# Batch loop of a gated cross-attention layer: input statistics moved one batch further ahead, routing offsets taken into a matrix product, and new orders on TensorE and ScalarE

## The diff under test

VectorE takes the statistics of the input of batch b+3 at the end of step b, behind `choose`, where those of batch b+2 stood near the start. The sums of the second statistics go behind the reduction of the maximum. The region offsets of the experts, which were a VectorE addition, become a third matmul into the same product; the picked place is reduced straight into the row numbers. The maximum is folded to 256 columns before the last bank, and the last bank is then taken in two halves of 256. ScalarE does `normalize2` one step later, between the first exponentials, and takes `keep_tops` ahead of three of them. TensorE's single products move by one block of scores, and the weighted sum is cut after 8 and 17 chunks of 26 instead of 6 and 13.

```diff
@@ GpSimd step
-                if has(2):
-                    reciprocal_std(b + 2, par)
...
+                if has(3):
+                    reciprocal_std(b + 3, 1 - par)
@@ ScalarE step
                 if has(-1):
                     exponential_last(b - 1, 1 - par)
-                    for k in range(4):
-                        exponential(b - 1, 1 - par, k)
+                    exponential(b - 1, 1 - par, 0)
+                if has(-3):
+                    normalize2(b - 3, 1 - par)
                 if has(0):
                     keep_tops(b)
                 if has(-3):
                     keep_xn2(b - 3)
+                if has(-1):
+                    exponential(b - 1, 1 - par, 1)
+                    exponential(b - 1, 1 - par, 2)
                 if has(-2):
                     divide_o(b - 2)
                 if has(-1):
+                    exponential(b - 1, 1 - par, 3)
                     exponential(b - 1, 1 - par, 4)
...
-                if has(-2):
-                    normalize2(b - 2, par)
@@ VectorE
+            def fold_tops(b):
+                wait(dve, "max_step", STEPS * b + PAIRS - 2)
+                dve.tensor_tensor(tops_q[:, :], tops[:, 0:T * 128], tops[:, T * 128:], ALU.max).then_inc(S["max_step"], 1)
+
             def last_tops(b):
-                wait(dve, "max_step", PARTS * b + PAIRS - 1)
-                dve.tensor_tensor(tops_q[:, :], tops[:, 0:T * 128], tops[:, T * 128:], ALU.max).then_inc(S["max_step"], 1)
+                for c in range(2):
+                    block = ps_s[:, (PAIRS - 1) * BANK + c * T * 128:(PAIRS - 1) * BANK + (c + 1) * T * 128]
+                    if c == 0:
+                        wait(dve, "scores_done", PARTS * b + PAIRS)
+                    wait(dve, "max_step", STEPS * b + PAIRS - 1 + c)
+                    dve.tensor_tensor(tops_q[:, :], block, tops_q[:, :], ALU.max).then_inc(S["max_step"], 1)
...
-            def add_region(b):
+            def pick_place(b, par):
...
-                dve.tensor_tensor(place[:, :, :], ps_place, region_f[:, :, :], ALU.add).then_inc(S["place_step"], 1)
+                dve.tensor_tensor(place[:, :, :], ps_place, onehot[:, par, :, :], ALU.mult).then_inc(S["place_step"], 1)
 
             def find_place(b, half, par):
-                wait(dve, "place_step", 3 * b + 1)
-                dve.tensor_tensor(place[:, :, :], place[:, :, :], onehot[:, par, :, :], ALU.mult).then_inc(S["place_step"], 1)
-                wait(dve, "place_step", 3 * b + 2)
-                dve.tensor_reduce(row_f[:, :], place[:, :, :], AX.X, ALU.add).then_inc(S["place_step"], 1)
-                wait(dve, "place_step", 3 * b + 3)
+                dve.tensor_tensor(seen[:, 0, :], seen[:, 1, :], onehot[:, par, 1, :], ALU.add).then_inc(S["seen_step"], 1)
+                wait(dve, "place_step", b + 1)
                 wait(dve, scattered[par], 16 * T * half)
-                dve.tensor_copy(row_new[par][:, :], row_f[:, :]).then_inc(S["row_ready"], 1)
-                dve.tensor_tensor(seen[:, 0, :], seen[:, 1, :], onehot[:, par, 1, :], ALU.add).then_inc(S["seen_step"], 1)
...
+                dve.tensor_reduce(row_new[par][:, :], place[:, :, :], AX.X, ALU.max).then_inc(S["row_ready"], 1)
@@ VectorE step
-                if has(2):
-                    statistics(b + 2, par)
                 if has(0):
                     more_tops(b, 1)
+                    more_tops(b, 2)
                 if has(-3):
                     find_top(b - 3, 1 - par)
                 if has(-4):
-                    add_region(b - 4)
-                if has(0):
-                    more_tops(b, 2)
+                    pick_place(b - 4, par)
+                if has(0):
+                    more_tops(b, 3)
                 if has(-4):
                     find_place(b - 4, half - 2, par)
-                if has(0):
-                    more_tops(b, 3)
                 if has(-2):
                     result(b - 2)
                 if has(0):
                     more_tops(b, 4)
-                    more_tops(b, 5)
+                    fold_tops(b)
                     last_tops(b)
                 if has(-2):
-                    statistics2(b - 2, par)
+                    statistics2(b - 2)
                 if has(0):
                     negated_max(b)
+                if has(-2):
+                    statistics2_sums(b - 2, par)
                 if has(-3):
                     choose(b - 3, 1 - par)
...
+                if has(3):
+                    statistics(b + 3, 1 - par)
@@ TensorE
-                pe.matmul(flat(ps_place), ones[:, :], flat(seen[:, :, :]), start=True, stop=False)
+                pe.matmul(flat(ps_place), ones[:, :], flat(region_top[:, :, :]), start=True, stop=False)
+                pe.matmul(flat(ps_place), ones[:, :], flat(seen[:, :, :]), start=False, stop=False)
                 pe.matmul(flat(ps_place), before[:, :], flat(onehot[:, par, :, :]), start=False, stop=True).then_inc(S["places_done"], 1)
@@ TensorE step
-                    pe.wait_ge(S["less_done"], PARTS * B)
+                    pe.wait_ge(S["less_done"], PARTS * (B - 1) + 3)
                     gate(0, 0)
                     up(0, 0)
...
-                    weigh(b - 1, earlier, 1 - par, 0, range(0, 6))
+                    weigh(b - 1, earlier, 1 - par, 0, range(0, 8))
                 if has(0):
                     turn_max(b)
...
-                    weigh(b - 1, earlier, 1 - par, 0, range(6, KC))
+                    weigh(b - 1, earlier, 1 - par, 0, range(8, KC))
+                    weigh(b - 1, earlier, 1 - par, 1, range(0, 4))
                 if has(0):
                     spread(b)
...
-                    weigh(b - 1, earlier, 1 - par, 1, range(KC))
+                    weigh(b - 1, earlier, 1 - par, 1, range(4, KC))
```

More of the change, by code:

```diff
@@ L27, in flamingo_layer @@
     PARTS = PAIRS + 1
+    STEPS = PAIRS + 2
     A = D + 1
@@ L47, in flamingo_layer @@
     assert FIRST >= 4 and GROUPS - FIRST >= 2 and G * 128 == BANK and G == 2 * T and NJ > 3 * DEPTH
+    assert (E - 1) * REGION < 256
     assert KF == 2 * PAIRS and PAIRS == 6 and 0 < KR and 2 * T * 128 == BANK
@@ L117, in flamingo_layer @@
         region_i = sb("region_i", [128, T, E], I32)
-        region_f = sb("region_f", [128, T, E])
+        region_top = sb("region_top", [128, T, E], BF16)
         top = sb("top", [128, 2, T])
@@ L124, in flamingo_layer @@
         place = sb("place", [128, T, E])
-        row_f = sb("row_f", [128, T])
         row_new = [sb(f"row_new{i}", [128, T], U32) for i in range(2)]
@@ L188, in flamingo_layer @@
                  "veps2_ready rstd2_ready shift2_part shift2_ready xn2_ready xn2_turned xn2_new_ready xn2_hi_ready logits_done "
-                 "rank_ready top_ready route_step onehot_ready seen_step seen_ready places_done place_step row_ready numbered numbers_kept "
+                 "rank_ready top_ready route_step onehot_ready seen_step seen_ready region_clear places_done place_step row_ready numbered numbers_kept "
                  "e_top_ready score_ready xs_ready counted table_step table_ready "
@@ L479, in step @@
                     scale_rows(b - 4, half - 2, par)
-                if has(2):
-                    reciprocal_std(b + 2, par)
+                if starting(b):
+                    reciprocal_std(2, 0)
+                if type(b) is int and b == B + 1:
+                    reciprocal_std2(b - 2, par)
                 if has(-3):
@@ L487, in step @@
                     add_bias(b + 2)
-                if has(-2):
+                if has(-2) and (type(b) is not int or b <= B):
                     reciprocal_std2(b - 2, par)
+                if has(3):
+                    reciprocal_std(b + 3, 1 - par)
                 if splits(b):
@@ L555, in keep_tops @@
                 wait(act, "scores_done", PARTS * b + 1)
-                wait(act, "max_step", PARTS * (b - 1) + PAIRS)
+                wait(act, "max_step", STEPS * (b - 1) + PAIRS - 1)
                 act.activation(tops[:, :], ps_s[:, 0:BANK], ACT.Copy).then_inc(S["tops_kept"], 1)
@@ L651, in wide_silu @@
                 act.activation(silu_wide[c], ps_gate[c], ACT.Silu).then_inc(S["wide_silu"], 1)
+            normalize2(B - 2, 0)
             wide_silu(0, 0)
@@ L701, in _ @@
             dve.memset(seen[:, :, :], 0.0).then_inc(S["pad_ready"], 1)
+            dve.memset(region_top[:, :, :], 0.0).then_inc(S["region_clear"], 1)
             def statistics(b, par):
@@ L720, in more_tops @@
                 else:
-                    wait(dve, "max_step", PARTS * b + k - 1)
+                    wait(dve, "max_step", STEPS * b + k - 1)
                 dve.tensor_tensor(tops[:, :], ps_s[:, k * BANK:(k + 1) * BANK], tops[:, :], ALU.max).then_inc(S["max_step"], 1)
+            def fold_tops(b):
+                wait(dve, "max_step", STEPS * b + PAIRS - 2)
+                dve.tensor_tensor(tops_q[:, :], tops[:, 0:T * 128], tops[:, T * 128:], ALU.max).then_inc(S["max_step"], 1)
```

(76 more changed lines are left out.)

## The computation

```python
# x (16, 256, 128); ctx_1024 (16, 1601, 128); 8 experts, FF = 256; all float32
q = _layernorm(x) @ Wq.T + bq
k = ctx_1024 @ Wk.T
v = ctx_1024 @ Wv.T + bv
attn = softmax(q @ k.T / sqrt(128)) @ v @ Wo.T + bo        # by batch
x = x + tanh(g_xattn) * attn
h = _layernorm(x)                                          # 4096 tokens
logits = h @ router_w.T
e = argmax(logits); score = sigmoid(max(logits))
hs = h * score
moe = (silu(hs @ expert_gate[e]) * (hs @ expert_up[e])) @ expert_down[e]
sh = (silu(h @ shared_gate) * (h @ shared_up)) @ shared_down
return x + tanh(g_ffn) * (moe + sh)
```

## Baseline

| | before |
|---|---|
| median of 3 runs | 375.38 us (373.7 to 375.77) |
| profiled execution | 371.81 us, span 370.0 us |
| TensorE matmul | 342.3 us busy, 93% |
| VectorE | 264.6 us busy, 72% |
| ScalarE | 195.0 us busy, 53% |
| GpSimd | 176.1 us busy, 48% |
| chain that ended last | PE 55%, DVE 18%, issue 11%, ACT 7%, POOL 4% |

### Profiler output for the unedited kernel

One profiled execution on the slowest core, in us unless ns is written; L12 is line 12 of the kernel. 1 busy time (PEld: TensorE's weight loads), 2 busy tenths in 40 slices (PEclk: granted clock), 3 DMA queues, 4 the chain that ended last, 5 costly groups with the idle time before them and its releaser, 6 DMA issues.

```text
span 370.0 us, 8754 instructions
## 1 busy us (share of the span) xinstructions
PE 342.3 (93%) x2304; PEld 301.3 (81%) x2305; DVE 264.6 (72%) x788; ACT 195.0 (53%) x514; POOL 176.1 (48%) x312
## 2 busy tenths in 40 slices
PE   6888999999999999999999999988896999999995
PEld 5778899889888888888888888967775888888784
DVE  2767777887888888888888887762575666666445
ACT  2364586584764846648567476365130554555420
POOL 7411233555655556564565632424470365656640
PEclk9999999999999999999999999999699899999999
DMA  6970541733606426155162350303112232332175
GB/s 213 312 233 3 179 138 41 236 89 134 205 24 213 127 93 213 39 188 157 63 219 66 128 181 18 101 0 96 48 58 58 57 91 84 86 85 80 50 267 189
DMA packets 45612, 44.98 MB, mean 122 GB/s; under 512 B 3088, under 2 KB 40096, under 8 KB 45584
## 3 DMA queue, kind: packets, MB, share of 16 engines
q1 hardware_dynamic: 43312, 39.97, 34.8%
q0 software_dynamic: 2272, 4.67, 3.8%
HBM read 36.87 MB, written 7.76 MB: 121 GB/s over the span
## 4 chain that ended last, share of the span: by engine, by line
PE 55%; DVE 18%; issue 11%; ACT 7%; POOL 4%; DMA 2%; SPq 1%; DVEq 1%; ACTq 1%; POOLq 0%
PE ps_o L1106 12%; PE ps_s L1070 12%; DVE tops L722 5%; PE ps_s L1348 5%; PE ps_s L1320 3%; DVE tops_q L726 3%; PE ps_s L1322 3%; PE ps_s L1321 3%; PE ps_s L1335 2%; PE ps_q L1149 2%; DVE probs_t_all L744 2%; ACT probs_t_all L552 2%; POOL rstd L424 1%; PE ps_s L1155 1%; PE ps_q L1088 1%
## 5 line engine op out<-in xcount | busy, mean ns | idle before, releaser
L1070 PE MATMUL ps_s<-q_t,ctx_raw 128*128 128x256 f32 x384 | 100.6, 383 | 1.4 <-ACT q_t L529 1.1
L1106 PE MATMUL ps_o<-ctx_rows_all,probs_t_all 128*128 128x129 f32 (+1 forms) x832 | 100.4, 274 | 0.0
L1106 PEld LDWEIGHTS ps_o<-ctx_rows_all,probs_t_all 128*128 128x128 f32 (+1 forms) x832 | 97.8, 191 | 1.8 <-issue 0.3
L1070 PEld LDWEIGHTS ps_s<-q_t,ctx_raw 128*128 128x128 f32 x384 | 66.3, 190 | 7.2 <-issue 1.7
L722 DVE TENSOR_TENSOR tops<-ps_s,tops 128x512 f32<-128x512 f32 x80 | 55.1, 689 | 10.4 <-PE ps_s L1070 5.1
L744 DVE TENSOR_TENSOR probs_t_all<-ps_s,less_max 128x512 f32<-128x512 f32 x96 | 58.7, 677 | 0.0
L552 ACT ACTIVATE probs_t_all<-probs_t_all 128x512 f32<-128x512 f32 x96 | 56.3, 623 | 0.4 <-DVE probs_t_all L744 0.4
L509 POOL DMA_INDIRECT token_y<-y_sorted,numbers x39 | 37.3, 958 | 35.6 <-DVE y_sorted L1004 18.8
L474 POOL DMA_INDIRECT sorted_x<-xs,row_new x32 | 33.0, 1032 | 35.0 <-DVE row_new L811 29.3
L563 ACT ACTIVATE spread_max<-ident,neg_max 128x128 fp32r<-128x128 f32 x32 | 11.1, 394 | 54.6 <-DVE neg_max L734 54.6
L685 ACT ACTIVATE ctx_raw<-ps_s 128x256 f32<-128x256 f32 x39 | 15.0, 384 | 28.8 <-PE ps_s L1322 28.8
(11 more groups left out here) (166 smaller groups left out, 674.4 us busy)
## 6 DMA issues: line engine op xcount, KB each, us to landing
ctx_raw<-ctx_t SPq DMA_DIRECT2D x16, 800.5 KB, 6.3
ctx_rows_all<-ctx_n SPq DMA_DIRECT2D x16, 768.0 KB
x_sorted<-sorted_x SPq DMA_DIRECT2D x39, 64.5 KB
w_raw<-expert_gu SPq DMA_DIRECT2D x8, 256.0 KB, 5.0
probs_t_all<-token_y SPq DMA_DIRECT2D x4, 512.0 KB, 7.0
out<-X SPq DMA_DIRECT2D x7, 256.0 KB, 2.9
X<-x SPq DMA_DIRECT2D x1, 1536.0 KB, 9.3
token_y<-y_sorted,numbers POOLq DMA_INDIRECT x39, 2.2
```

The lines of the kernel that those rows point to most:

```text
L1070: last = pe.matmul(ps_s[:, c * T * 128:(c + 1) * T * 128], ctx_raw[par][:, c * 128:(c + 1) * 128], q_t[par][:, :], start=True, stop=True)
L1106: last = pe.matmul(ps_o[:, t * A:(t + 1) * A], probs_t[par][0:n, c, t, :], ctx_rows[par][0:n, c, :], start=(c == 0), stop=(c == KC - 1))
```

## Expected

VectorE's stretch from the subtraction to the last maximum and TensorE's own work were taken to share the bound. From 375.4 us, some 10 us of TensorE's idle time came off and 2 us of ScalarE waits were added: 367 us, range 361 to 374.

## Measured

Faster: a run takes 3.7% less time than it did.

The changed kernel took 360.03 us (median; 359.47 to 360.36) beside 374.54 us (373.14 to 375.77) of the kernel before: ratio 0.9628, 95% interval 0.9592 to 0.9663. That is 14.5 us. The profiled executions took 371.81 and 360.36 us, 11.4 us apart; the time of before spreads over 2.6 us from execution to execution, and the trace shows one of its short ones.

The account below looks back on a forecast made before the run.

Parts of the forecast that it names:

- the wait that it named: Batch loop: TensorE's transpose of the folded maximum waits for VectorE 13 times, 6.7 us in all; this wait should vanish.
- The product of the places: VectorE's step in the batch loop: the change merges a product that took 0.73 us.
- The 2 us added for weight loads and small waits: TensorE: some 2 us to be won beside the 6.7 us of waits for the last maximum.
- a shift of two chunks: TensorE in the batch loop: the transpose of the maximum goes behind two more chunks, so its wait should vanish.
- The new waits on ScalarE: TensorE waits for ScalarE's second normalization and turned output: 0.1 to 0.3 us in each of 14 steps, about 2 us.
- the rival: ScalarE waits of some 0.8 us a step eat the whole gain and end at 378 us; slower had chance 0.08.
- about 1 us, for the first shared product: TensorE behind the loop: about 1 us won of its 1.6 us wait, since fewer banks need to be freed.

## Afterwards

### Why the prediction was right in its direction and too small

The forecast was 367 us, a range of 361 to 374 us; the kernel took 360.03 us instead of 374.54 us.

**The main cause.** Two stretches got shorter: the batch loop by 7.4 us and the path behind the last batch by 5.9 us; elsewhere the two traces give back 1.8 us. In the loop it was VectorE's input statistics, moved into its pause, together with orders of TensorE and ScalarE that fit. With the statistics alone put back at the front of the step the kernel took 367.66 us, 7.6 us more, a step grew from 14.43 to 15.12 us, and the loop took 219.01 us, as before the change. Behind the last batch it was mainly one edit on GpSimd, which at the last step takes the reciprocal deviation of the last batch ahead of a scatter. With it alone undone the kernel took 363.92 us, 3.9 us more, and this path 5.3 us more.

**The loop: right in its sum and in the wait that it named.** The prediction said that TensorE regularly waited for VectorE's last maximum (6.7 us in all), that the statistics would fit into the 0.92 us pause, that VectorE would reach the last maximum about 1.5 us earlier, and that only TensorE's idle time could be won: about 9 us less 2 us of new waits. The trace shows 219.01 us before and 211.64 us after from the first to the last spread of a maximum, 7.4 us less. VectorE needs 1.6 us less from the subtraction to the last maximum, and the wait for the maximum fell to 0.2 us. The product of the places was not merged away, as the prediction has it: it stayed, and takes 0.17 us. The 2 us added for weight loads and small waits were an allowance; no run separates them.

**The place of the coupling: incomplete.** The prediction saw one meeting point, the transpose of the maximum. There is a second, the transpose of the next input, which overwrites the PSUM region from which VectorE picks the places. With the statistics at the front, TensorE waited there 9 times, 4.9 us in the loop, though the transpose of the maximum had 0.59 us to spare. With the chain of small instructions that turns the picked places into row numbers put back (four behind that point in place of two) the middle steps stayed at 14.40 us.

**The orders of ScalarE and TensorE: too little was made of them.** The prediction took them for a cost and a shift of two chunks. Alone, with the two edits behind the loop, they left the loop at 218.33 us; but without them VectorE's part made the kernel slower, 380.44 us, with steps of 16.0 to 16.2 us. The new waits on ScalarE that were forecast at 2 us did come out at 2.0 us in 8 waits within the loop, at the second normalization; the rival (such waits of 0.8 us a step, 378 us in all) did not occur. Its time was also added up wrongly: 0.8 us in 14 steps on top of 375.4 - 10 us gives 376.6 us, not 378 us.

**The path behind the loop: the step that failed.** It stood in the sum with about 1 us, for the first shared product, and everything else behind the loop stood at nothing. That one term was nearly right. The first shared product no longer waits its 1.6 us, other waits (0.95, 0.38 and 0.17 us) come in its place, and the last weighted sum starts 0.6 us earlier. What was left out lies behind that sum. The drain (from the last spread to the count of the routed tokens), cut at the start of the last weighted sum, in us:

| kernel | up to the last weighted sum | behind it | of the drain at 1.2 GHz |
|---|---|---|---|
| before | 9.26 | 23.62 | 6.8 |
| changed | 8.65 | 18.29 | 0 |
| changed, GpSimd's edit undone | 8.64 | 23.63 | 4.6 |
| changed, GpSimd's edit undone and the first shared product late again | 12.02 | 23.84 | 13.0 |
| changed, old chain for the places | 8.64 | 19.23 | 0 |
| before, with the new orders of ScalarE and TensorE and both edits behind the loop | 8.65 | 19.22 | 0 |

GpSimd's edit is worth 5.3 us behind the weighted sum when it alone is undone, and the kernel before shows the same 23.6 us there. The prediction did not speak of this edit. Without it, the power that gives the last batch's deviation starts behind two scatters of 1.0 to 1.1 us that wait for row numbers; TensorE then stood 3.63 us instead of 0.46 us, and the granted clock fell to 1.2 GHz behind that wait. The shorter chain for the places is worth 0.9 us of the same stretch.

The clock makes the price of a wait depend on what surrounds it. With the first shared product held back as well, 1.3 us of wait cost 3.6 us, because the granted clock fell to 1.2 GHz for 6.8 us right behind it. In the kernel before, the same product waited 1.6 us and the clock did not fall there. So those 3.6 us are what the late product would cost in the changed kernel, and not a part of what the change won.

The Trainium skill, in "TensorE: Matmul & The Clock Gate", Part 1, says that a gate passes half or all of the array's clock pulses depending on how busy TensorE has lately been. The profile of the run with both edits undone agrees with the two levels: it shows a granted clock of 0.50 in those 6.8 us and 1.00 behind them.

**What stays open.** The medians differ by 14.5 us and the two traces by 11.4 us. The remaining 3 us can't be placed, since only one execution of each was traced; the traced one of the kernel before, 371.81 us, is shorter than all four that were timed beside the changed kernel. The totals of the kernels with something undone were taken at other times than the changed kernel's, and the kernel before then took 1.0 to 1.8 us less than 374.54 us, so the 7.6 and 3.9 us can be off by as much. In the kernel before, the 6.8 us at the lower clock began ahead of its own wait for the last batch (1.4 us), and which edit removed them there was not tested alone. Nor was it measured what the earlier fold to 256 columns brings by itself; with the statistics at the front it brought nothing to the loop's 219.01 us.

### What to carry to other kernels

When two engines run nearly full beside each other, list every buffer that both of them use: slack counts only up to the next one, and work put into a pause pays when it leaves the stretch ahead of it. Orders on several engines are one change; half of such a change made this kernel 2% slower. Read the drain of a pipeline as its own kernel, engine by engine: there no batch covers an instruction that waits in front of an urgent one, and a microsecond of idle on TensorE can bring several at the lower clock. And an edit undone in the changed kernel gives its price there, which need not be its share of the change: compare the same stretch in the kernel before as well.

### What the runs showed of the hardware

A vector product with two operands in SBUF took longer beside one of GpSimd's instructions. In the kernel before, the product of the places (128x16) and GpSimd's split ran together for the same 0.73 us:

```profile
143.63 0.73 POOL L434 TENSOR_TENSOR xn_lo<-xn_new,xn_hi 128x256 f32 x1
143.65 0.73 DVE L806 TENSOR_TENSOR place<-place,onehot 128x16 f32<-128x16 f32 x1
```

That product had a median of 0.64 us over 11 steps. In 8 of them it began behind the split's start and ended 0.03 to 0.04 us behind its end; in the other 3, one of which began ahead of the split, it took 0.17 us. In the changed kernel it reads PSUM and one-hot values, and its 12 records lie between 0.174 and 0.176 us; with its two SBUF operands but moved to another time, as in the run with the old chain for the places, it took 0.17 us. The Trainium skill, in "SBUF — State Buffer", section "SBUF: two separate sides", says that a VectorE instruction with two SBUF inputs and a GpSimd instruction that reads SBUF take a shared pair of ports exclusively, each for its whole length. The rows of the product agree with that: it ended with GpSimd's instruction.

The fold of the maximum (128x256, also two SBUF operands), the same instruction in both kernels, had a median of 0.884 us before and 0.426 us after. Before, in 10 of 13 steps, it fell where one of GpSimd's scatters ended and an addition began, and both were longer than elsewhere (the addition 0.95 us instead of 0.74 us); after, it falls within one scatter in 12 of 14 steps. So this was not one instruction waiting for the other's end alone, and what held them up was not tested. How much of the total these lengths are was not measured either.

What TensorE did before the granted clock fell: in the run with both edits behind the loop undone, waits of 0.95 and 1.32 us with 0.4 us of work between them stood ahead of 6.8 us at 1.2 GHz; in the run with GpSimd's edit alone undone, a wait of 3.63 us; in the kernel before, waits of 0.80 and 1.03 us ahead of the fall at 258.4 us. A single wait of 1.60 us at 244.6 us in the kernel before was followed by no fall. At 1.2 GHz a 128x512 product took 0.63 us where it takes 0.39 to 0.40 us at 2.4 GHz.
